# Latent attention: four row buffers, a later scatter, and a new order in slot 0

## Chip, core and metric

The kernel runs on one core of a Trainium2 chip. The metric is device time in microseconds of one execution. The kernel before took 1317.56 us (median of 3 runs, 1315.38 to 1326.54).

## The reference, cut to what matters

```python
x = x + 0.5 * ffn(layernorm(x))      # x: 16 x 256 tokens, 128 wide
x = x + attn(layernorm(x))           # 8 heads of queries, one shared key and value head
x = x + 0.5 * ffn(layernorm(x))      # the same weights as the first ffn
# ffn(x): x = x + mla(rmsnorm(x)): 16 heads of 8, keys and values from a latent of 64, rotary, causal softmax
#         x = x + moe(rmsnorm(x)): each token goes to one of 4 experts (argmax), hidden 512, relu
```

Everything is float32. The change touches the latent attention (mla), which runs twice, and the rows that it hands to the experts (moe).

## The kernel before

Five phases follow each other: latent attention, experts, multi-query attention, latent attention, experts. A latent attention phase (`mla_phase`) treats the 16 batch elements of 256 tokens one per step. Its order is written out by hand for each engine: a loop over steps i from -4 to 18, and in each step over six slots. A slot deals with one unit of the scores (`UNITS`: some heads of one 128-token tile), and holds small jobs of other batch elements (offsets such as i+3 or i-2), so that about seven elements are in the pipeline at once. Engines run in order and meet only through semaphores. "Element b" below is the batch element b.

What happens around the change, per step:

- TensorE (PE) in slot 0: `out_t(i-2)` (transposes of the normalised heads), the value products of i-1, `max_t(i)` (line 825, transposes of the row maxima), score bounds and plain scores of i+1, shifted scores of i-1. In slot 1: `wo(i-2)` (line 819, output projection), which needs `onT`, then `un_t`, `gate`, and so on. The plain scores give row maxima (DVE, line 661), the shifted scores the exponentials.
- ScalarE (ACT) in slot 0: `upper(i+2, 1)` (line 510) rounds the rotated keys `rot` into their high part, `copy_out("out_t")` (line 496) takes the heads into `onT`, `take_products` (line 515), then `mt_hi` (line 576), the high part of the maxima; last the exponentials of unit 4 (line 502).
- VectorE (DVE) in slot 0: `lower_maxima` (line 666) needs `mt_hi`; in slot 1 `add_attention(i-2)` (line 674) writes the sum into a row buffer.
- GpSimd (POOL) in slot 5: `scatter_rows(i-3)` (line 460: two indirect DMAs that write 256 finished rows to the experts' regions in HBM), `rotate(i+3, 1)` (line 419: the rotated keys), then `causal` (line 433: selections that zero what a query may not see, on the probabilities of unit 3). In slot 0: `lower(i+2, 1)` (line 425: the low part of the keys), then `causal` of unit 4; in slot 1 `causal` of unit 5, on which the value products of slot 3 wait.
- SyncE (SP) per step: `max_rows(i)`, two DMAs of the maxima's parts into the score operand `stack`; then `stack(i+2)`, four DMAs (line 369) of the queries' and keys' high and low parts, which wait for the shifted scores of i-1, `upper` and `lower`.

The rows of an element (norm, sum, input, number) stand in `rows[b % 2]`, two buffers. Four places wait until the scatter of element b-2 has landed before they write there or to `pos`: `number_rows`, `carry_input`, `add_attention` and `place`. The code of the old order on GpSimd:

```python
if s == 0 and ok(i + 2): lower(i + 2, 1)
...
if s == 5 and ok(i - 3): scatter_rows(i - 3)
...
if s == 5 and ok(i + 3): rotate(i + 3, 1)
...
if ok(i + off): causal(i + off, v)
```

Of the kernel before, what the change touches and what calls it, by code (L numbers as in the profile page):

```python
# [9 lines left out]
I32 = mybir.dt.int32  # L10
# [6 lines left out]
P = 128  # L17
# [164 lines left out]
PICK = 5  # L182
PLACE = 4
ROW = 8
HALF = 64
PLAIN_ROWS = 60
SHIFTED_ROWS = 62
# [58 lines left out]
def mla_phase(nc, T, S, base, L=None, A=None):  # L246
# [3 lines left out]
    with tiles:  # L250
# [30 lines left out]
        on = sb("on", [P, KT * MH, MD])  # L281
        onT = sb("onT", [D, SEQ])
        lshift = sb("lshift", [P, KT])
        rows = [sb(f"rows{n}", [P, KT, ROW_W]) for n in range(2)]
        square = sb("square", [P, KT, D])
        ss = sb("ss", [P, KT])
        g_veps = sb("g_veps", [P, KT])
# [38 lines left out]
        def ok(b):  # L326
            return 0 <= b < NB
# [63 lines left out]
        def _(pool):  # L391
# [51 lines left out]
                pool.tensor_tensor(g_rs[:, :], g_veps[:, :], T.neghalf[:, 0, 0:KT], ALU.pow).then_inc(S.g_rnorm, 1)  # L443

            def number_rows(b):
                if ok(b - 2):
                    pool.wait_ge(S.sorted[b % 2], scattered(b - 2))
                pool.iota(rows[b % 2][:, :, ROW_ID:ROW_W].bitcast(I32), [[P, KT], [0, ROW_W - ROW_ID]], base=b * SEQ,
                          channel_multiplier=1).then_inc(S.ids, 1)

            def scatter_rows(b):
                if L and b == 0:
                    pool.wait_ge(L.spare_rows, NE * 16)
                if L and b == NB - 1:
                    pool.wait_ge(L.spare_rows, 2 * NE * 16)
                pool.wait_ge(S.place, (n(b)) * PLACE)
                pool.wait_ge(S.xn, n(b))
                pool.wait_ge(S.ids, n(b))
                for k in range(KT):
                    pool.indirect_dma_start(out=T.sorted_rows[base // NB][:, :],  # L460
                                            out_offset=bass.IndirectOffsetOnAxis(ap=pos[b % 2][:, k:k + 1], axis=0),
                                            in_=rows[b % 2][:, k, :], in_offset=None).then_inc(S.sorted[b % 2], 16)

            if L:
                make_constants(pool, T, L)
# [1 line left out]
            for i in steps:  # L467
                for s in range(SLOTS):
                    if L and i == FIRST_STEP and s == SLOTS - 1:
                        make_buffers(pool, T, L)  # L470
                    if s == 0 and ok(i + 2):
                        lower(i + 2, 1)
                    if s == 3 and ok(i - 2):
                        gate_factors(i - 2)
                    if s == 4 and ok(i - 2):
                        number_rows(i - 2)
                    if s == 5 and ok(i - 3):
                        scatter_rows(i - 3)
                    if s == 2 and ok(i + 3):
                        latent_factors(i + 3)  # L480
                        rotate(i + 3, 0)
                    if s == 3 and ok(i + 3):
                        lower(i + 3, 0)
                    if s == 5 and ok(i + 3):
                        rotate(i + 3, 1)
                    if s == 4 and ok(i + 4):
                        scale_factors(i + 4)
                    off, v = SCORE_SLOTS[s]
                    if ok(i + off):
                        causal(i + off, v)  # L490

        @block.scalar
        def _(act):
# [31 lines left out]
            def squares(b):  # L525
                act.wait_ge(S.taken["wo"], n(b))
                act.wait_ge(S.g_veps, n(b - 1))
                for k in range(KT):
                    ins = act.activation(square[:, k, :], rows[b % 2][:, k, ROW_U:ROW_U + D], ACT.Square,
                                         accum_out=ss[:, k:k + 1])  # L530
                ins.then_inc(S.squares, 1)

            def carry_input(b):
                if ok(b - 2):
                    act.wait_ge(S.sorted[b % 2], scattered(b - 2))
                act.activation(rows[b % 2][:, :, ROW_X:ROW_X + D],
                               X[:, cols(b * SEQ, SEQ)].rearrange("p (k d) -> p k d", d=D), ACT.Copy)

            def norm_sums(b):
                act.wait_ge(S.g_rnorm, n(b))  # L540
                for k in range(KT):
                    ins = act.activation(rows[b % 2][:, k, ROW_XN:ROW_XN + D], rows[b % 2][:, k, ROW_U:ROW_U + D],
                                         ACT.Copy, scale=g_rs[:, k:k + 1])
                ins.then_inc(S.xn, 1)

# [3 lines left out]
            for i in steps:  # L549
                for s in range(SLOTS):  # L550
                    if L and i == FIRST_STEP + 1 and s == SLOTS - 1:
                        copy_marks(act, T, L, 2)
                    if s == 0 and ok(i + 2):
                        upper(i + 2, 1)
                    if s == 2 and ok(i - 2):
                        squares(i - 2)
                    if s == 3 and ok(i + 3):
                        norm_latents(i + 3)
                    if s == 3 and ok(i - 2):
                        carry_input(i - 2)  # L560
                    if s == 4 and ok(i - 2):
                        norm_sums(i - 2)
                    if s == 5 and ok(i - 2):
                        if L and i == 2:
                            act.wait_ge(L.rest, 2 * 16)
                        act.wait_ge(S.turn["gate"], n(i - 3))
                        copy_out("gate_t", i - 2, xgT[:, :], misc["gate_t"][:, 0:SEQ], scale=T.norm2[:, 0:1])
                    if s == 0 and ok(i - 2):
                        act.wait_ge(S.turn["wo"], n(i - 3))
                        copy_out("out_t", i - 2, onT[:, :], misc["out_t"][:, 0:SEQ])  # L570
                    if s in VALUE_SLOTS and ok(i + VALUE_SLOTS[s][0]):
                        take_products(i + VALUE_SLOTS[s][0], VALUE_SLOTS[s][1])
                    if s == 0 and ok(i):
                        act.wait_ge(S.turn["max_t"], n(i))
                        act.wait_ge(S.maxrow, (n(i) - 1) * MAXROW_DMAS)
                        act.activation(mt_hi[:, :], misc["max_t"][0:MH, 0:SEQ], ACT.Copy).then_inc(S.mt_hi, 1)
                    if s == 1 and ok(i + 3):
                        act.wait_ge(S.turn["q"], n(i + 2))
                        copy_out("un_t", i + 3, unT[:, :], misc["un_t"][:, 0:SEQ], scale=T.norm1[:, 0:1])
                    if s == 3 and ok(i + 3):  # L580
                        upper(i + 3, 0)
                    if s == 4 and ok(i + 3):
                        act.wait_ge(S.turn["v"], n(i + 1))
                        act.wait_ge(S.turn["k"], n(i + 1))
                        copy_out("latent_t", i + 3, latT[:, (i + 3) % 2, :], misc["latent_t"][0:LAT, 0:SEQ], ACT.Identity,
                                 scale=T.ln_g[:, 0:1], bias=T.ln_b[:, 0:1])
                    if s == 4 and ok(i + 2):
                        b = i + 2
                        act.wait_ge(S.ov_full[1], n(b - VA_BUFS))
                        if L and b == 0:  # L590
                            act.wait_ge(L.zeroed, 3)
                        blocks = va[b % VA_BUFS][:, :].rearrange("p (a c x) -> p a c x", c=3, x=VW)
                        copy_out("v", b, blocks[:, :, 0:3:2, 0:MD],
                                 misc["v"][:, 0:KT * D].rearrange("p (a c x) -> p a c x", c=2, x=MD))
                    off, v = SCORE_SLOTS[s]
                    if ok(i + off):
                        exponentials(i + off, v)

        @block.vector
        def _(dve):  # L600
# [67 lines left out]

            def add_attention(b):
                dve.wait_ge(S.turn["wo"], n(b))  # L670
                if ok(b - 2):
                    dve.wait_ge(S.sorted[b % 2], scattered(b - 2))
                for k in range(KT):
                    ins = dve.scalar_tensor_tensor(rows[b % 2][:, k, ROW_U:ROW_U + D], un[:, b % UN_RING, k, :],
                                                   ratio[:, b % UN_RING, k:k + 1], misc["wo"][:, k * D:(k + 1) * D],
                                                   op0=ALU.mult, op1=ALU.add)
                ins.then_inc(S.taken["wo"], 1)
# [72 lines left out]
        def _(pe):  # L750
            def turn(kind, b):
# [31 lines left out]
                elif kind == "gate_t":  # L783
                    pe.wait_ge(S.xn, n(b))
                    for k in range(KT):
                        ins = pe.transpose(bank[:, k * P:(k + 1) * P], rows[b % 2][:, k, ROW_XN:ROW_XN + D], T.ident[:, :])
                elif kind == "gate":
                    pe.wait_ge(S.taken["gate_t"], n(b))
                    if L and b == 0:
# [960 lines left out]
```

## Time and profile before

| | |
|---|---|
| median of 3 runs | 1317.56 us |
| profiled execution, its own time | 1335.96 us |
| its span, first to last instruction | 1334.2 us |
| mean granted TensorE clock (1.0 is 2.4 GHz, 0.5 is 1.2 GHz) | 0.881 |
| PE, DVE, ACT, POOL busy | 1114.5, 861.2, 689.0, 718.7 us |
| latent attention phases | 5 to 377 us, and 854 to 1222 us |

Durations come from the profiled execution. A busy share is an average over phases with different limits, so the steps of one phase are read on their own: "round" below is the time from one `max_t` on PE (the first matmul of line 825) to the next, one per step.

### The profile page before, as it was taken

The numbers are of one execution on the slowest core, as the hardware profiler recorded it, in microseconds if no ns is written. First come the engines' busy times: TensorE is split into PE (matmuls) and PEld (weight loads), VectorE is DVE, ScalarE is ACT, GpSimd is POOL, SyncE is SP. The second block draws the span as 40 slices with busy tenths as digits, with TensorE's granted clock in tenths as the row PEclk, the third lists the DMA queues.
The fourth block names the chain that finished last, engine by engine and source line by source line (L and its number), as shares of the span: only waits on it lengthen the run. The fifth ranks groups of instructions, "written<-read, shape, count | busy, mean of one in ns | idle before, by whom it ended". The sixth has DMA issues, their size and how long they took to land. (4 is left out here: it accounts for less than half of the span.)

```text
span 1334.2 us, 27733 instructions
## 1 busy us (share of the span) xinstructions
PE 1114.5 (84%) x8968; PEld 793.7 (59%) x8968; DVE 861.2 (65%) x2332; ACT 689.0 (52%) x1877; POOL 718.7 (54%) x1269
## 2 busy tenths in 40 slices
PE   3899999999739928888989889479999999982995
PEld 2566666666527717676767667346666666651674
DVE  4677677777324427999898998356877777732343
ACT  4256555566512207777777777224756556651221
POOL 6467767775514433434353443345777777652254
PEclk9689889989759969999999999756999899965998
DMA  5343342332144530000000000022232332301561
GB/s 143 89 113 117 94 127 69 74 84 59 39 174 171 205 83 5 1 1 0 0 0 0 0 1 1 0 64 66 67 91 59 78 91 62 88 27 69 213 224 68
DMA packets 52313, 97.29 MB, mean 73 GB/s; under 512 B 5664, under 2 KB 35816, under 8 KB 52192
## 3 DMA queue, kind: packets, MB, share of 16 engines
q1 hardware_dynamic: 45280, 77.53, 20.9%
q0 software_dynamic: 6912, 18.24, 3.7%
q8 instruction: 65, 1.06, 0.3%
q14 instruction: 56, 0.46, 0.1%
HBM read 36.49 MB, written 25.03 MB: 46 GB/s over the span
## 5 line engine op out<-in xcount | busy, mean ns | idle before, releaser
L502 ACT ACTIVATE mla_pr<-mla_st 128x512 f32<-128x512 f32 x384 | 207.4, 592 | 167.8 <-PE mla_st L840 167.4
L661 DVE TENSOR_REDUCE mla_mx<-mla_mxp 128x2 f32<-128x512 f32 (+1 forms) x384 | 246.5, 683 | 71.6 <-PE mla_mxp L864 68.6
L433 POOL TENSOR_SCALAR_AFFINE_SELECT mla_pr<-mla_pr 128x256 f32<-128x256 f32 (+1 forms) x384 | 180.3, 485 | 139.4 <-ACT mla_pr L502 134.4
L852 PE MATMUL mla_mxp<-neg,ident_bf 128*128 128x256 bf16 (+1 forms) x384 | 113.7, 349 | 20.1 <-DVE mla_mx L661 19.2
L1373 ACT ACTIVATE mqa_pr<-mqa_s,mqa_nmax 128x256 f32<-128x256 f32 x256 | 118.5, 472 | 12.9 <-DVE mqa_nmax L1457 11.7
L864 PE MATMUL mla_mxp<-stack 60*128 60x256 f32 (+1 forms) x1024 | 120.9, 340 | 0.0
L886 PE MATMUL mla_ov<-mla_pr,va 128*32 128x256 f32 (+1 forms) x2048 | 113.6, 370 | 4.5 <-POOL mla_pr L433 4.4
L864 PEld LDWEIGHTS mla_mxp<-stack 60*128 60x128 f32 x1024 | 82.8, 214 | 56.3 <-issue 48.4
L1466 DVE TENSOR_SCALAR mqa_pr<-mqa_pr,mqa_recs 128x256 f32<-128x256 f32 x256 | 112.1, 479 | 4.5
L1550 PE MATMUL mqa_ptp<-ident,mqa_pr 128*128 128x128 f32 x512 | 81.1, 281 | 36.8 <-DVE mqa_pt L1297 31.3
L840 PE MATMUL mla_st<-stack 62*128 62x256 f32 (+1 forms) x1024 | 101.2, 300 | 6.3 <-ACT mla_pr L502 6.3
L1081 DVE TENSOR_SCALAR moe_h<-moe_hp,moe_w 128x512 f32<-128x512 f32 x44 | 32.9, 748 | 106.3 <-PE moe_hp L1124 106.3
L1133 PEld LDWEIGHTS moe_yp<-moe_w,moe_h 128*128 128x128 f32 x704 | 87.5, 192 | 21.6 <-issue 21.6
L1550 PEld LDWEIGHTS mqa_ptp<-ident,mqa_pr 128*128 128x128 f32 x512 | 56.2, 141 | 70.3 <-DVE mqa_pr L1466 45.5
L1346 POOL TENSOR_TENSOR mqa_qst<-mqa_q_all,mqa_qst 64x512 fp32r<-64x512 f32 x64 | 81.6, 1276 | 28.6 <-ACT mqa_q_all L1385 28.6
L886 PEld LDWEIGHTS mla_ov<-mla_pr,va 128*32 128x32 f32 x2048 | 64.8, 122 | 45.3 <-issue 25.1
L1133 PE MATMUL moe_yp<-moe_w,moe_h 128*128 128x128 f32 x704 | 89.2, 275 | 0.0
L1124 PE MATMUL moe_hp<-moe_xT,moe_w 128*128 128x512 f32 x176 | 87.4, 621 | 1.6 <-DMA moe_w<-in_experts 1.6
L1457 DVE TENSOR_REDUCE mqa_nmax<-mqa_s 128x2 f32<-128x512 f32 x128 | 86.6, 677 | 2.4 <-PE mqa_s L1538 2.3
L840 PEld LDWEIGHTS mla_st<-stack 62*128 62x128 f32 x1024 | 82.5, 209 | 8.8 <-ACT mla_pr L502 3.6
L1024 ACT ACTIVATE moe_h<-moe_hp,moe_w 128x512 f32<-128x512 f32 x44 | 30.2, 687 | 107.5 <-PE moe_hp L1124 107.5
L1316 POOL TENSOR_SCALAR mqa_veps<-mqa_mv 128x2 f32<-128x2 f32 x16 | 3.1, 193 | 149.2 <-issue 132.7
(183 smaller groups left out, 2514.0 us busy)
## 6 DMA issues: line engine op xcount, KB each, us to landing
stack<-mla_parts SPq DMA_DIRECT2D x128, 256.0 KB, 4.5
moe_rows<-sorted_rows SPq DMA_DIRECT2D x22, 784.0 KB, 4.5
moe_w<-in_experts SPq DMA_DIRECT2D x22, 578.0 KB, 5.5
sorted_rows<-spare SPq DMA_DIRECT2D x8, 784.0 KB, 3.5
X<-middle SPq DMA_DIRECT2D x4, 512.0 KB, 6.0
sorted_rows<-mla_rows,mla_pos POOLq DMA_INDIRECT x64, 2.7
weights<-in_weights SPq DMA_DIRECT2D x1, 867.5 KB, 11.1
middle<-moe_o,moe_rows POOLq DMA_INDIRECT x44, 3.3
```

The lines of the kernel that those rows point to most:

```text
L433: ins = pool.affine_select(out=view, in_=view, compare_op=ALU.is_ge, fill=0.0, base=0, pattern=[[0, heads], [1, P]], channel_multiplier=-1)
L502: act.activation(pr[:, 2 * v + half, :], st[half][:, :], ACT.Exp, scale=MSCALE)\
L661: dve.tensor_reduce(mx[b % 2][:, t, half * HH + h:half * HH + h + heads], heads_of(mxp[half], v), AX.X, ALU.max, negate=True).then_inc(S.m ...
L840: ins = pe.matmul(st[half][:, m * size:(m + 1) * size], keys(buf, half, SHIFTED_ROWS, h + m, t0, P), queries(buf, half, SHIFTED_ROWS, h + ...
L852: pe.matmul(heads_of(mxp[half], v)[:, :, t * P:(t + 1) * P], T.ident_bf[:, :], T.neg[:, 0:heads, :], start=True, stop=False, skip_group_ch ...
L864: ins = pe.matmul(mxp[half][:, m * size:(m + 1) * size], queries(buf, half, PLAIN_ROWS, h + m, t * P, P), keys(buf, half, PLAIN_ROWS, h + ...
L886: ins = pe.matmul(ov[2 * VW * m:2 * VW * (m + 1), kt * P:SEQ], va[b % VA_BUFS][:, block_at:block_at + 2 * VW], pr[:, 2 * v + half, at:at + ...
L1124: pe.matmul(hp[q][:, :], w[c % W_BUFS][:, W_IN + q * P:W_IN + (q + 1) * P], xT[buf][:, :], start=True, stop=True)\
L1133: ins = pe.matmul(yp[buf][:, k * D:(k + 1) * D], h[q][:, k * P:(k + 1) * P], w[c % W_BUFS][:, W_OUT + q * D:W_OUT + (q + 1) * D], start=(q ...
L1373: ins = act.activation(pr[:, h % PR4, t, :], sp_[s][:, t * SEQ:(t + 1) * SEQ], ACT.Exp, bias=nmax[:, h, t:t + 1], accum_out=sums[:, h, t:t ...
L1466: ins = dve.tensor_scalar(pr[:, h % PR4, t, :], pr[:, h % PR4, t, :], recs[:, h, t:t + 1], None, ALU.mult)
L1550: ins = pe.transpose(ptp[:, at:at + P], pr[:, h % PR4, t, kt * P:(kt + 1) * P], T.ident[:, :])
```

## The change

- `PLACED = 4`: the row buffers become four, `rows[b % 4]`. `number_rows`, `carry_input` and `add_attention` wait for the scatter of b-4 instead of b-2; `place` still waits for that of b-2 (the two `pos` tiles stay), and `scatter_rows` itself now waits for it too.
- GpSimd: `lower(i+2, 1)` in slot 0 and `scatter_rows(i-3)` in slot 5 come behind the `causal` of their slot. In slot 5 the order is then rotate, causal, scatter; in slot 0 causal, lower.
- ScalarE, slot 0: `upper(i+2, 1)` comes behind `copy_out("out_t")`, `take_products` and `mt_hi`.

```diff
+PLACED = 4
...
-        rows = [sb(f"rows{n}", [P, KT, ROW_W]) for n in range(2)]
+        rows = [sb(f"rows{n}", [P, KT, ROW_W]) for n in range(PLACED)]
...  number_rows (and likewise carry_input, add_attention)
-                if ok(b - 2):
-                    pool.wait_ge(S.sorted[b % 2], scattered(b - 2))
-                pool.iota(rows[b % 2][:, :, ROW_ID:ROW_W].bitcast(I32), ...
+                if ok(b - PLACED):
+                    pool.wait_ge(S.sorted[b % 2], scattered(b - PLACED))
+                pool.iota(rows[b % PLACED][:, :, ROW_ID:ROW_W].bitcast(I32), ...
...  scatter_rows
+                if ok(b - 2):
+                    pool.wait_ge(S.sorted[b % 2], scattered(b - 2))
                 pool.wait_ge(S.place, (n(b)) * PLACE)
...  the loop on GpSimd
-                    if s == 0 and ok(i + 2):
-                        lower(i + 2, 1)
                     if s == 3 and ok(i - 2):
                         gate_factors(i - 2)
                     if s == 4 and ok(i - 2):
                         number_rows(i - 2)
-                    if s == 5 and ok(i - 3):
-                        scatter_rows(i - 3)
...
                     if ok(i + off):
                         causal(i + off, v)
+                    if s == 0 and ok(i + 2):
+                        lower(i + 2, 1)
+                    if s == 5 and ok(i - 3):
+                        scatter_rows(i - 3)
...  the loop on ScalarE
-                    if s == 0 and ok(i + 2):
-                        upper(i + 2, 1)
...
                         act.activation(mt_hi[:, :], misc["max_t"][0:MH, 0:SEQ], ACT.Copy).then_inc(S.mt_hi, 1)
+                    if s == 0 and ok(i + 2):
+                        upper(i + 2, 1)
```

## Rows read from the trace of the kernel before

**Rows 1.** Windows (us, busy per engine, PEclk, DMA): single rounds, then nine rounds of each phase.

```profile
107.12:123.67 16.55, 16.34 (x186) 11.59 (x183) 14.03 (x43) 11.30 (x29) 12.44 (x27) 1.00 0.43 117
...
142.32:165.07 22.75, 21.24 (x186) 14.25 (x183) 14.64 (x43) 11.81 (x31) 15.11 (x31) 0.77 0.37 105
...
165.07:183.50 18.43, 16.86 (x186) 11.69 (x182) 14.07 (x43) 11.71 (x31) 14.73 (x31) 1.00 0.43 123
...
123.67:305.64 181.97, 168.20 (x1643) 115.36 (x1639) 127.84 (x381) 105.63 (x279) 133.30 (x267) 0.90 0.35 94
...
970.02:1147.26 177.24, 163.92 (x1643) 113.46 (x1639) 128.56 (x381) 105.08 (x279) 133.10 (x267) 0.92 0.32 78
```

**Rows 2.** Waits of PE (us, times, longest), 100 to 300 us, then 960 to 1140.

```profile
PE mla_misc L819 <- ACT mla_onT L496: 9.5, 9, 1.2
...
PE mla_misc L819 <- ACT mla_onT L496: 9.2, 9, 1.1
```

**Rows 3.** Timeline (start, us, ..., [idle before <-releaser]) of PE, round with scatter.

```profile
167.34 0.68 PE L819 MATMUL mla_misc<-latent_weights,mla_onT 128*128 128x128 f32 x4 [1.00 <-ACT mla_onT L496]
```

**Rows 4.** Timeline of ACT in the same round.

```profile
163.37 1.08 ACT L502 ACTIVATE mla_pr<-mla_st 128x512 f32<-128x512 f32 x2 [0.77 <-PE mla_st L840]
...
166.51 0.42 ACT L510 ACTIVATE mla_parts<-mla_rot 128x256 fp32r<-128x256 f32 x1 [2.06 <-POOL mla_rot L419]
...
166.84 0.37 ACT L496 ACTIVATE mla_onT<-mla_misc 128x256 f32<-128x256 f32 x1
...
167.36 0.36 ACT L576 ACTIVATE mla_mt_hi<-mla_misc 16x256 fp32r<-16x256 f32 x1
```

**Rows 5.** Timeline of POOL, from one scatter to the next.

```profile
163.32 1.09 POOL L460 DMA_INDIRECT sorted_rows<-mla_rows,mla_pos  x1 [0.17 <-issue]
...
164.71 1.00 POOL L460 DMA_INDIRECT sorted_rows<-mla_rows,mla_pos  x1 [0.30 <-issue]
...
165.74 0.74 POOL L419 TENSOR_TENSOR mla_rot<-mla_t_cos,mla_t_sin 128x256 f32<-128x256 f32 x1
...
167.16 0.72 POOL L425 TENSOR_TENSOR mla_parts<-mla_rot,mla_parts 128x256 fp32r<-128x256 f32 x1
...
168.27 0.88 POOL L433 TENSOR_SCALAR_AFFINE_SELECT mla_pr<-mla_pr 128x256 f32<-128x256 f32 x2 [0.39 <-ACT mla_pr L502]
...
171.23 1.22 POOL L433 TENSOR_SCALAR_AFFINE_SELECT mla_pr<-mla_pr 128x512 f32<-128x512 f32 x2 [2.08 <-ACT mla_pr L502]
...
181.85 1.08 POOL L460 DMA_INDIRECT sorted_rows<-mla_rows,mla_pos  x1 [0.17 <-issue]
```

**Rows 6.** Timeline of ACT at the head of the round at 107.12, no scatter ahead.

```profile
106.27 0.42 ACT L510 ACTIVATE mla_parts<-mla_rot 128x256 fp32r<-128x256 f32 x1
```

**Rows 7.** Timeline of POOL in that round.

```profile
109.10 0.89 POOL L433 TENSOR_SCALAR_AFFINE_SELECT mla_pr<-mla_pr 128x256 f32<-128x256 f32 x2 [1.45 <-ACT mla_pr L502]
...
111.42 1.22 POOL L433 TENSOR_SCALAR_AFFINE_SELECT mla_pr<-mla_pr 128x512 f32<-128x512 f32 x2 [1.43 <-ACT mla_pr L502]
```

**Rows 8.** Timeline of PE and of SP in that round.

```profile
113.47 1.51 PE L886 MATMUL mla_ov<-mla_pr,va 128*32 128x256 f32 x32
...
110.82 2.61 SPq L369 DMA_DIRECT2D stack<-mla_parts  x4
```

**Rows 9.** Timeline of DVE: that round's sum, and the later round's norm_rows.

```profile
109.48 0.58 DVE L674 SCALAR_TENSOR_TENSOR mla_rows<-mla_un,mla_ratio,mla_misc 128x128 f32<-128x128 f32 x2
...
164.29 0.60 DVE L619 TENSOR_SCALAR mla_un<-X,mla_mv,mla_rs 128x128 f32<-128x128 f32 x2
```

**Rows 10.** Line 460, the scatter: duration of its issues, time to landing.

```profile
L460 POOL DMA_INDIRECT sorted_rows<-mla_rows,mla_pos x64: 957/976/1233, 122.0 to 1220.9; - x64
...
DMA to landing us min/median/max: 2.6/2.7/4.3
```

**Rows 11.** Windows: up to where the granted clock fell, and after.

```profile
143.50:147.50 4.00, 2.65 (x24) 1.98 (x23) 2.16 (x6) 2.52 (x7) 2.48 (x6) 1.00 0.29 104
...
147.50:157.50 10.00, 10.00 (x74) 6.53 (x72) 6.05 (x22) 4.39 (x13) 5.68 (x12) 0.50 0.64 169
```

More of the change, by code:

```diff
@@ L445, in number_rows @@
             def number_rows(b):
-                if ok(b - 2):
-                    pool.wait_ge(S.sorted[b % 2], scattered(b - 2))
-                pool.iota(rows[b % 2][:, :, ROW_ID:ROW_W].bitcast(I32), [[P, KT], [0, ROW_W - ROW_ID]], base=b * SEQ,
+                if ok(b - PLACED):
+                    pool.wait_ge(S.sorted[b % 2], scattered(b - PLACED))
+                pool.iota(rows[b % PLACED][:, :, ROW_ID:ROW_W].bitcast(I32), [[P, KT], [0, ROW_W - ROW_ID]], base=b * SEQ,
                           channel_multiplier=1).then_inc(S.ids, 1)
@@ L461, in scatter_rows @@
                                             out_offset=bass.IndirectOffsetOnAxis(ap=pos[b % 2][:, k:k + 1], axis=0),
-                                            in_=rows[b % 2][:, k, :], in_offset=None).then_inc(S.sorted[b % 2], 16)
+                                            in_=rows[b % PLACED][:, k, :], in_offset=None).then_inc(S.sorted[b % 2], 16)
             if L:
@@ L528, in squares @@
                 for k in range(KT):
-                    ins = act.activation(square[:, k, :], rows[b % 2][:, k, ROW_U:ROW_U + D], ACT.Square,
+                    ins = act.activation(square[:, k, :], rows[b % PLACED][:, k, ROW_U:ROW_U + D], ACT.Square,
                                          accum_out=ss[:, k:k + 1])
@@ L533, in carry_input @@
             def carry_input(b):
-                if ok(b - 2):
-                    act.wait_ge(S.sorted[b % 2], scattered(b - 2))
-                act.activation(rows[b % 2][:, :, ROW_X:ROW_X + D],
+                if ok(b - PLACED):
+                    act.wait_ge(S.sorted[b % 2], scattered(b - PLACED))
+                act.activation(rows[b % PLACED][:, :, ROW_X:ROW_X + D],
                                X[:, cols(b * SEQ, SEQ)].rearrange("p (k d) -> p k d", d=D), ACT.Copy)
@@ L541, in norm_sums @@
                 for k in range(KT):
-                    ins = act.activation(rows[b % 2][:, k, ROW_XN:ROW_XN + D], rows[b % 2][:, k, ROW_U:ROW_U + D],
+                    ins = act.activation(rows[b % PLACED][:, k, ROW_XN:ROW_XN + D], rows[b % PLACED][:, k, ROW_U:ROW_U + D],
                                          ACT.Copy, scale=g_rs[:, k:k + 1])
@@ L670, in add_attention @@
                 dve.wait_ge(S.turn["wo"], n(b))
-                if ok(b - 2):
-                    dve.wait_ge(S.sorted[b % 2], scattered(b - 2))
+                if ok(b - PLACED):
+                    dve.wait_ge(S.sorted[b % 2], scattered(b - PLACED))
                 for k in range(KT):
-                    ins = dve.scalar_tensor_tensor(rows[b % 2][:, k, ROW_U:ROW_U + D], un[:, b % UN_RING, k, :],
+                    ins = dve.scalar_tensor_tensor(rows[b % PLACED][:, k, ROW_U:ROW_U + D], un[:, b % UN_RING, k, :],
                                                    ratio[:, b % UN_RING, k:k + 1], misc["wo"][:, k * D:(k + 1) * D],
@@ L785, in turn @@
                     for k in range(KT):
-                        ins = pe.transpose(bank[:, k * P:(k + 1) * P], rows[b % 2][:, k, ROW_XN:ROW_XN + D], T.ident[:, :])
+                        ins = pe.transpose(bank[:, k * P:(k + 1) * P], rows[b % PLACED][:, k, ROW_XN:ROW_XN + D], T.ident[:, :])
                 elif kind == "gate":
```

## The prediction

> **What bounds the kernel now.** I read the windows of single rounds first, because the page's shares mix five phases. Of nine full rounds in each attention phase, three kinds stand in [rows 1]: the round at 107.12 takes 16.55 us, the one at 165.07 18.43, the one at 142.32 22.75. PE is busy in 16.34 of the first, so 16.55 is nearly what PE's own work takes at the full clock. All thirteen small jobs already run in that round; what it lacks is a scatter ahead of it, since the first scatter comes at its end. So the other rounds hold 1.88 us of waiting, and those at a lower clock more.
>
> The waits say which: line 819, the output projection, waits for `onT` from ACT nine times in each phase, about 1.0 us each [rows 2, 3]. ACT's timeline shows why [rows 4]: its exponentials end at 164.45, then it idles 2.06 us until 166.51 for `rot` from POOL, with `upper` at the head of its slot 0, and takes the heads only at 166.84 and the maxima at 167.36. POOL's timeline ends the chain [rows 5]: from 163.15 to 165.71 it issues the two scatters, and `rotate` stands behind them at 165.74. In the round without a scatter `upper` starts at 106.27 without idling [rows 6]. The chain is scatter, `rotate`, `upper`, `onT`, projection; DVE's maxima, and with them PE's next bounds, come late by the same stall.
>
> A second cost hangs on it. The granted clock falls from 1.0 (2.4 GHz) to 0.5 (1.2 GHz) at 147.5, just after a stretch of 4.0 us in which PE was busy for only 2.65, and stays there for 10 us in which PE never idles [rows 11]. The stalled stretch is in it.
>
> **The change part by part.** *Scatter behind the selection, slot 5.* Removed from ahead of `rotate`: two issues of 1.09 and 1.00 us with pauses of 0.17 and 0.30, 2.56 us [rows 5]. `rot` is then ready at about 163.9 instead of 166.5, before ACT has finished its exponentials at 164.45, so the 2.06 us of idling go. What the round then takes I read from the round that has no scatter ahead: 16.55, a saving of 1.88 per round. It is the nearest row, as every other job is in it. From below the saving could be just the 1.0 us of visible idling [rows 3]; from above the 1.88 plus what the clock gives back.
>
> *What the scatter meets in its new place.* Behind it on POOL stand `causal` of unit 4, `lower`, `causal` of unit 5, then the factors of the next element. POOL's whole turn is 18.53 us from scatter to scatter, less waits of 0.39 and 2.08: 16.06 us of work [rows 5]. That fits into 16.55 with 0.49 to spare. Locally: in the round without a scatter POOL idles 1.45 and 1.43 ahead of those two selections [rows 7], 2.88 in all, into which 2.56 go. `lower` only changes places within the stretch. If that cover is gone, PE feels it after another 0.83: the selection of unit 5 ends at 112.64, its value products start at 113.47 [rows 7, 8]. I cost it at nothing, with an upper bound of 0.3 us a round, 5 us in all, should each pair take its longest issue (1.23, against the median 0.98 [rows 10]) and the late selection meet PE.
>
> *The scatter's DMAs.* They leave 3 us later relative to `rotate` and land 2.7 us after issue, 4.3 at most [rows 10]. SP's queue keeps its order; its two small DMAs of the maxima now go out beside the scatter, but the scores that use them come just ahead of the value products at 113.47, some 5 us after the maxima, and the four of `stack` still wait for the scores at 110.82 [rows 8]. Nothing.
>
> *`upper` behind the maxima on ACT.* 0.33 us (166.51 to 166.84) leave the way of `onT` and `mt_hi`. With `rot` early this buys nothing more, since 16.55 was reached with the old order; its work is to keep ACT from idling should `rot` be late. Queued behind it are the exponentials of unit 4, for which ACT idles in that round anyway. Who waits for `upper`: `lower` and SP's first `stack` DMA, wanted at 110.82, some 2.5 us after its new place. Nothing.
>
> *`lower` behind the selection.* Its 0.72 us [rows 5] move from about 107 to about 111 us, where SP wants it for the third of its DMAs, near 112. If it were late, `stack` would be, and that is used a whole round later. Nothing.
>
> *Four row buffers.* Without them the move would bring a wait: `add_attention` writes at 109.48 [rows 9], while the scatter of two elements earlier would leave POOL only then and land 2.6 us after. With four it waits for one issued two rounds earlier. The new wait in `scatter_rows` and the old one in `place` name the scatter of two rounds back, 30 us earlier: nothing, on POOL and DVE alike.
>
> **The sum.** The eighteen rounds take 181.97 + 177.24 = 359.21 us [rows 1]. At 18.43 each they would take 331.7, so low clock costs 27.5. At 16.55 each they take 297.9: the stall is worth 33.8, stall and low clock together 61.3. The profiled execution of 1335.96 would become 1274.7. The median of the runs is 18.4 below that execution, and I can't see why: if all of the difference is low clock that those runs lack, the gain left is 42.9, if none of it is, 61.3. That makes 1274.7 or 1256.3 for the median; I take the middle, **1265**.
>
> Whether low clock goes with the stall is the choice that weighs most. For it: in the round without a stall, at 107.12, the clock is 1.00 [rows 1], and it fell right after the stretch in [rows 11]. The Trainium skill, page "TensorE: Matmul & The Clock Gate", section on HAM oscillation, puts the fall down to long idle gaps, as in waits on DMA, longer than any stall here; by that rule the stall is not what brings the clock down, and the falls would stay. The next section there, on psum-queue depth-cycling, lets short idling between groups do it; by that one they go with the stall. The row speaks for the second, and the first is a rival.
>
> **Rivals.** *The stall goes, the low clock stays.* The rounds at low clock keep their extra, the gain is 33.8: 1283.8. For it: the round at 165.07 has the same stall and a clock of 1.00 [rows 1], so the stall alone doesn't decide. Against: the round without it. This is what the page's first rule gives.
>
> *POOL becomes the bound.* It has 0.49 us to spare. If issues or selections grow by about 1.4 us in their new company, the round is near 17.5, the gain of the stall halves to 17 us, and half the low clock stays: about 1287 to 1293.
>
> *Slower: the scatter itself stretches.* In its new place it delays the selections on which PE's value products of slot 3 wait. The turn of POOL passes 18.43 when a pair costs 2.4 us more than its 2.56; at 3 us more the round is 19.06, and eighteen rounds lose 11.3 us: 1329. For it: POOL has no other slack. Against: the issues were 0.96 to 1.23 in all 64 cases, and 1.00 even beside `norm_rows` on DVE at 164.29 [rows 5, 9, 10]. The Trainium skill, page "SBUF — State Buffer", warns that DVE in its two-port modes, `tensor_scalar` among the operations, keeps GpSimd from writing descriptors for the whole instruction. By that rule the neighbours of the scatter matter; the trace, with 1.00 beside 0.96, does not show it here, and the new neighbours on DVE are the maxima, not `norm_rows`.
>
> *Nothing changes.* PE waits at line 819 for something else, such as the maxima of DVE, and the round stays at 18.43: 1317. Against it is the whole round at 107.12.
>
> **Chances.** Forecast 0.62; low clock stays 0.20; POOL bound 0.08; nothing 0.05; slower 0.05. About 1% is what a measurement of this kernel can tell from no change. Faster by more than 1%: the first three, 0.90; within 1% 0.05; slower 0.05. The range starts at 1251, 5 us under the larger gain, since the shorter rounds at each phase's end also lose some waiting on the maxima; it ends at 1288, the first rival with 4 of the 5 us that the scatter's place may cost. It leaves out the last three cases.
>
> **What would show it.** Right: rounds between 16.4 and 16.9 us; no wait of line 819 for `onT`; ACT not idle for `rot`; POOL's `rotate` ahead of the scatter, and its waits shrunk from 2.47 to about 0.5 a round; no wait of DVE's line 674 for a scatter; a granted clock of 1.0 through most of both phases. Wrong: PE waiting for POOL at line 886, or PEclk of 0.5 in every second round as before.

## The result, and the profile after

The changed kernel takes 1262.43 us (median of 4 runs, 1256.95 to 1268.83), against 1321.2 for the kernel before in the same count of runs: a ratio of 0.9558, interval 0.9492 to 0.9624. The forecast was 1265 in a range of 1251 to 1288. The profiled execution went from 1335.96 to 1268.83 us, 67.1 less.

Windows of the kernel after, as in [rows 1] (start and end, length, busy us and instruction counts of PE, of PE's weight loads, DVE, ACT and POOL, granted clock, DMA share, GB/s): one round, nine rounds of each phase, and the round that follows the nine of the first phase.

```profile
156.55:173.13 16.58, 16.33 (x186) 11.59 (x182) 14.20 (x43) 11.87 (x31) 14.78 (x30) 1.00 0.50 140
...
123.41:272.77 149.36, 147.15 (x1642) 104.37 (x1638) 126.66 (x381) 106.87 (x279) 130.96 (x265) 1.00 0.42 113
935.54:1084.76 149.22, 147.06 (x1642) 104.31 (x1638) 126.46 (x381) 106.88 (x279) 130.81 (x265) 1.00 0.37 92
272.77:287.55 14.78, 13.56 (x170) 9.31 (x167) 11.19 (x28) 10.23 (x26) 9.40 (x18) 1.00 0.42 103
```

The eighteen rounds take 298.58 us where [rows 1] had 359.21, and the granted clock is 1.00 through all of them; PE is busy in 147 of 149 us of each phase. ACT at the head of slot 0, for [rows 4]:

```profile
154.85 1.08 ACT L505 ACTIVATE mla_pr<-mla_st 128x512 f32<-128x512 f32 x2 [0.77 <-PE mla_st L843]
155.82 0.39 ACT L499 ACTIVATE mla_onT<-mla_misc 128x256 f32<-128x256 f32 x1
156.69 0.38 ACT L518 ACTIVATE mla_ot<-mla_ov 128x256 f32<-128x256 f32 x1 [0.48 <-PE mla_ov L889]
156.97 0.37 ACT L577 ACTIVATE mla_mt_hi<-mla_misc 16x256 fp32r<-16x256 f32 x1
157.25 0.40 ACT L513 ACTIVATE mla_parts<-mla_rot 128x256 fp32r<-128x256 f32 x1
```

`onT` follows the exponentials at once, and `upper` (line 513) has no idle time ahead of it. POOL, for [rows 5]:

```profile
154.66 0.72 POOL L420 TENSOR_TENSOR mla_rot<-mla_t_cos,mla_t_sin 128x256 f32<-128x256 f32 x1
155.52 0.89 POOL L434 TENSOR_SCALAR_AFFINE_SELECT mla_pr<-mla_pr 128x256 f32<-128x256 f32 x2
156.82 1.09 POOL L463 DMA_INDIRECT sorted_rows<-mla_rows,mla_pos  x1 [0.41 <-issue]
158.21 0.96 POOL L463 DMA_INDIRECT sorted_rows<-mla_rows,mla_pos  x1 [0.31 <-issue]
159.18 0.77 POOL L434 TENSOR_SCALAR_AFFINE_SELECT mla_pr<-mla_pr 128x256 f32<-128x256 f32 x2
159.91 0.73 POOL L426 TENSOR_TENSOR mla_parts<-mla_rot,mla_parts 128x256 fp32r<-128x256 f32 x1
160.86 1.22 POOL L434 TENSOR_SCALAR_AFFINE_SELECT mla_pr<-mla_pr 128x512 f32<-128x512 f32 x2 [0.22 <-ACT mla_pr L505]
```

`rot` is done at 155.38, while ACT still computes exponentials; the issues take 1.09 and 0.96 us (1.09 and 1.00 in [rows 5]), and of the waits of 0.39 and 2.08 there 0.22 is left. On PE the projection follows the scores without a wait:

```profile
157.43 0.40 PE L843 MATMUL mla_st<-stack 62*128 62x256 f32 x4
157.75 0.71 PE L822 MATMUL mla_misc<-latent_weights,mla_onT 128*128 128x128 f32 x4
```

DVE's wait for the maxima's high part fell from 2.87 us (first line, the kernel before) to 0.90. The sum stands at 158.92 without a wait, while the scatter leaves POOL only at 159.17:

```profile
167.75 0.41 DVE L666 TENSOR_TENSOR mla_mt_lo<-mla_misc,mla_mt_hi 16x256 fp32r<-16x256 f32 x1 [2.87 <-ACT mla_mt_hi L576]
...
157.38 0.41 DVE L669 TENSOR_TENSOR mla_mt_lo<-mla_misc,mla_mt_hi 16x256 fp32r<-16x256 f32 x1 [0.90 <-ACT mla_mt_hi L577]
...
158.92 0.58 DVE L677 SCALAR_TENSOR_TENSOR mla_rows<-mla_un,mla_ratio,mla_misc 128x128 f32<-128x128 f32 x2
```

### The profile page after: what moved, and what is told of

It reads as the page before. It is cut to its first block and busy times, and to the rows that moved or that the text cites. A ratio compares the mean times of both kernels' runs of the same rounds, so it can differ in the third digit from the quotient of the medians.

```text
span 1267.0 us, 27756 instructions
## 1 busy us (share of the span) xinstructions
PE 1069.6 (84%) x8968; PEld 770.1 (61%) x8968; DVE 859.8 (68%) x2332; ACT 691.7 (55%) x1877; POOL 716.1 (57%) x1269
## 5 line engine op out<-in xcount | busy, mean ns | idle before, releaser
L855 PE MATMUL mla_mxp<-neg,ident_bf 128*128 128x256 bf16 (+1 forms) x384 | 107.4, 333 | 15.9 <-DVE mla_mx L664 14.9
L867 PE MATMUL mla_mxp<-stack 60*128 60x256 f32 (+1 forms) x1024 | 114.5, 325 | 0.0
L889 PE MATMUL mla_ov<-mla_pr,va 128*32 128x256 f32 (+1 forms) x2048 | 105.8, 351 | 4.8 <-POOL mla_pr L434 4.7
L867 PEld LDWEIGHTS mla_mxp<-stack 60*128 60x128 f32 x1024 | 77.4, 200 | 50.7 <-issue 41.4
L843 PE MATMUL mla_st<-stack 62*128 62x256 f32 (+1 forms) x1024 | 95.4, 286 | 6.3 <-ACT mla_pr L505 6.3
L889 PEld LDWEIGHTS mla_ov<-mla_pr,va 128*32 128x32 f32 x2048 | 61.9, 116 | 40.4 <-issue 17.0
L463 POOL DMA_INDIRECT sorted_rows<-mla_rows,mla_pos x64 | 65.2, 1018 | 36.6 <-issue 36.6
```

What stands on the lines that cost most here:

```text
L843: ins = pe.matmul(st[half][:, m * size:(m + 1) * size], keys(buf, half, SHIFTED_ROWS, h + m, t0, P), queries(buf, half, SHIFTED_ROWS, h + ...
L855: pe.matmul(heads_of(mxp[half], v)[:, :, t * P:(t + 1) * P], T.ident_bf[:, :], T.neg[:, 0:heads, :], start=True, stop=False, skip_group_ch ...
L867: ins = pe.matmul(mxp[half][:, m * size:(m + 1) * size], queries(buf, half, PLAIN_ROWS, h + m, t * P, P), keys(buf, half, PLAIN_ROWS, h + ...
L889: ins = pe.matmul(ov[2 * VW * m:2 * VW * (m + 1), kt * P:SEQ], va[b % VA_BUFS][:, block_at:block_at + 2 * VW], pr[:, 2 * v + half, at:at + ...
```

## The experiments

The change has three parts: ACT's order, POOL's order, the four buffers. Five of the eight runs take them apart, three put a load in their place. POOL's order holds two moves, the scatter's and `lower`'s, and no run takes these two apart. Times are medians; the kernel before had 1322.19 us beside the runs of ACT's order alone, POOL's order with the buffers, two buffers and the full load on ACT, and 1323.68 beside the other four. The ratios are those on record; they can differ by up to 0.4% from the quotient of the medians.

| kernel | us | ratio to before | interval |
|---|---|---|---|
| all three parts | 1262.43 | 0.9558 | 0.9492 to 0.9624 |
| POOL's order and buffers | 1262.26 | 0.9506 | 0.9457 to 0.9554 |
| ACT's order and buffers | 1262.21 | 0.9535 | 0.9455 to 0.9615 |
| ACT's order alone | 1270.17 | 0.957 | 0.9518 to 0.9622 |
| buffers alone | 1323.1 | 1.0008 | 0.9963 to 1.0053 |
| ACT's and POOL's order, two buffers | 1340.31 | 1.0122 | 1.0079 to 1.0164 |
| all, ACT loaded so that PE waits as before | 1324.47 | 1.002 | 0.9975 to 1.0065 |
| all, ACT loaded with less | 1306.62 | 0.9886 | 0.9786 to 0.9987 |
| all, POOL loaded | 1273.28 | 0.9636 | 0.9556 to 0.9715 |

**ACT's order alone.**

```diff
-                    if s == 0 and ok(i + 2):
-                        upper(i + 2, 1)          # ahead of onT
...                      # behind mt_hi
+                    if s == 0 and ok(i + 2):
+                        upper(i + 2, 1)
```

> The kernel before with one edit: upper(i+2, 1) behind the maxima on ACT; scatter ahead of rotate and two row buffers as before. Theory (the chain is scatter, rotate, upper, onT, projection, and any link that is cut frees PE): onT no longer stands behind upper, the wait of line 819 goes, rounds of 16.6 to 17.0 us; the sum on DVE waits about 0.9 us a round for the scatter two elements back, of which PE sees 0.2; low clock mostly gone; 1265 to 1285 us. Rival (only the scatter's move frees the round): rounds stay near 18.4 us, 1310 to 1325.

Measured: 1270.17 us. The rounds alternate, 16.55 to 16.7 us and 17.3 to 19.2. The theory holds: cutting the chain at ACT is enough to free the projection, and the scatter may stay ahead of `rotate`. What is left is a wait that I had sized wrongly. It is longer (1.1 to 1.9 us on DVE in every second round, not 0.9 in each), and PE sees 0.4 to 1.35 us of it, not 0.2, at the latent product (line 764). One such round, first DVE, then PE, then the nine rounds of each phase:

```profile
139.78 0.73 DVE L674 SCALAR_TENSOR_TENSOR mla_rows<-mla_un,mla_ratio,mla_misc 128x128 f32<-128x128 f32 x2 [1.30 <-DMA sorted_rows<-mla_rows,mla_pos]
```

```profile
140.56 0.66 PE L764 MATMUL mla_misc<-latent_weights,mla_unT 128*128 128x64 f32 x4 [0.73 <-DVE mla_rows L674]
```

```profile
119.41:275.29 155.88, 149.75 (x1643) 105.89 (x1639) 126.36 (x381) 107.01 (x279) 131.38 (x267) 0.99 0.41 109
938.34:1091.79 153.45, 148.30 (x1643) 105.14 (x1639) 125.53 (x381) 106.89 (x279) 131.22 (x267) 1.00 0.36 90
```

The latent product shares its PSUM bank with the projection (`BANK`: both 2), so it waits until `add_attention` has read the projection, and that waits for a landing scatter.

**POOL's order and the buffers, ACT as before.** The edit is the reverse on ACT:

```diff
+                    if s == 0 and ok(i + 2):
+                        upper(i + 2, 1)          # ahead of onT again
...                      # behind mt_hi
-                    if s == 0 and ok(i + 2):
-                        upper(i + 2, 1)
```

> The changed kernel with ACT's old order: upper ahead of onT. Theory: rot is there before the exponentials end, so upper costs its 0.33 us at most, in ACT's idle time; rounds of 16.6 us, the time of the changed kernel (1262) within 0.5%. Rival (ACT's order carries the gain): the 2 us of idling for rot come back in part, rounds of 17 us or more, 1275 to 1300.

Measured: 1262.26 us, nine rounds in 149.37 and 149.28 us at a clock of 1.00. The theory holds; with `rot` early, ACT's order is worth nothing that these runs can tell.

**ACT's order and the buffers, POOL as before.**

```diff
-                    if s == 5 and ok(i - 3):     # behind causal; likewise lower
-                        scatter_rows(i - 3)
...                      # ahead of rotate, as before
+                    if s == 5 and ok(i - 3):
+                        scatter_rows(i - 3)
```

> The changed kernel with POOL's old order (scatter ahead of rotate, lower ahead of the selection): ACT's new order and four buffers alone. Theory (what the run with ACT's order alone still lost was the wait of the sum for the scatter): every round 16.6 us, no wait at the latent product, 1262 us within 0.6%. Rival (a late rot costs something that ACT's order does not hide): rounds of 17 us and more, 1270 to 1290.

Measured: 1262.21 us. The nine rounds, and ACT in one of them:

```profile
123.22:272.78 149.56, 148.45 (x1643) 105.06 (x1639) 125.95 (x381) 106.96 (x279) 131.20 (x267) 1.00 0.43 114
935.81:1085.15 149.34, 148.56 (x1642) 105.10 (x1639) 125.75 (x381) 106.97 (x279) 131.02 (x267) 1.00 0.37 93
```

```profile
158.05 0.42 ACT L513 ACTIVATE mla_parts<-mla_rot 128x256 fp32r<-128x256 f32 x1 [0.78 <-POOL mla_rot L420]
```

ACT still idles 0.78 us for the late `rot`, but nothing that PE needs soon stands behind it. With four buffers either order frees PE; the two are alternatives, not summands.

**The buffers alone.** The edit is `PLACED = 4` with its waits, in the kernel before.

> The kernel before with four row buffers alone, both old orders. Theory: no wait for a landing stood there before, so nothing changes: rounds of 18.4 us, 1322 within 1%. Rival (the buffers are worth something by themselves): 1300 or less.

Measured: 1323.1 us, ratio 1.0008, and the old wait in full (waits of PE, 110 to 300 us):

```profile
PE mla_misc L822 <- ACT mla_onT L499: 9.4, 9, 1.2
```

**Both orders with two buffers.**

```diff
-PLACED = 4
+PLACED = 2
```

> The changed kernel with PLACED = 2. Theory: the sum on DVE (line 677) waits about 1.9 us a round until the scatter of two elements back has landed, the maxima behind it are late by 1.7, PE waits about 1.2 us for them at its bounds; rounds of 17.8, 1284 us, up to 1300 if low clock comes back. Rival (the landing is hidden, the extra buffers do nothing): rounds of 16.6, 1262 us.

Measured: 1340.31 us, 1.2% slower than before the change. The wait on DVE came as expected, 1.92 us; PE again meets it at the latent product, not at the bounds. DVE and PE in a round of the second phase, the waits of PE in the first (120 to 315 us), then the nine rounds of each phase:

```profile
987.03 0.60 DVE L677 SCALAR_TENSOR_TENSOR mla_rows<-mla_un,mla_ratio,mla_misc 128x128 f32<-128x128 f32 x2 [1.92 <-DMA sorted_rows<-mla_rows,mla_pos]
```

```profile
987.69 0.55 PE L767 MATMUL mla_misc<-latent_weights,mla_unT 128*128 128x64 f32 x3 [1.41 <-DVE mla_rows L677]
```

```profile
PE mla_misc L767 <- DVE mla_rows L677: 21.9, 9, 4.4
```

```profile
122.63:313.81 191.18, 168.70 (x1643) 115.86 (x1639) 131.14 (x381) 108.24 (x279) 132.75 (x265) 0.87 0.33 88
982.68:1150.91 168.23, 153.66 (x1643) 107.98 (x1639) 128.35 (x381) 107.65 (x279) 131.62 (x265) 0.96 0.33 81
```

In the second phase PE waits 1.4 us in every round, in the first up to 4.4, longest in the first four rounds with a scatter ahead. Those are the steps in which SP also stores spare rows to HBM (line 378), and a scatter took up to 5.3 us to land there against a median of 2.7; that the stores delay it is a likely reason, not a shown one.

**ACT loaded, so that PE waits as before.** Three copies stand ahead of `onT`:

```diff
+                    if s == 0 and 4 <= i <= 12:              # ahead of onT
+                        for j, w in enumerate((960, 960, 960)):
+                            act.activation(spin[:, j, 0:w], T.latent_weights[:, 0:w], ACT.Copy)
```

> The changed kernel with three copies of 128x960 into a scratch tile on ACT ahead of onT, in steps 4 to 12 of both phases: some 2.4 us, so that the projection on PE waits about 1.0 us as before the change, with the scatter, POOL and the buffers as changed. Theory (low clock hangs on PE's stall): rounds of about 18.4, and the granted clock falls again in a third to a half of them: 1262 + 34 + 10 to 27, 1305 to 1325 us. Rival (low clock came with the scatter's old place, or not from the stall at all): rounds of 18.4 at a clock of 1.0, 1296 us.

Measured: 1324.47 us, the whole gain gone, with the scatter and the buffers in their new places. One wait on PE (1.2 us, against 1.0 in [rows 3]), and the nine rounds of each phase:

```profile
182.11 0.68 PE L826 MATMUL mla_misc<-latent_weights,mla_onT 128*128 128x128 f32 x4 [1.21 <-ACT mla_onT L500]
```

```profile
117.00:298.43 181.43, 166.37 (x1642) 115.05 (x1639) 129.58 (x381) 127.81 (x307) 132.56 (x265) 0.91 0.35 93
960.86:1139.63 178.77, 163.69 (x1642) 113.15 (x1639) 128.79 (x381) 127.89 (x307) 132.28 (x265) 0.92 0.31 76
```

That makes 360.2 us in eighteen rounds at a clock of 0.91 and 0.92, as [rows 1] had 359.21 at 0.90 and 0.92. Low clock came back with PE's wait, while the scatter kept its new place.

**ACT loaded with less.** The same with `(960, 960, 256)`.

> As the run with three copies on ACT, but 960, 960 and 256 columns: some 2.1 us, PE's wait at the projection about 0.6 us instead of 1.2. Theory A (low clock needs a stall as long as before): rounds of 17.7 at clock 1.0, 1262 + 20 = 1282. Theory B (any stall in that place brings it): low clock in a third of the rounds or more, 1290 to 1305.

Measured: 1306.62 us, just over theory B; against the kernel before, the interval only just leaves out no change. Waits of PE from 120 to 280 us, then the nine rounds of each phase:

```profile
PE mla_misc L826 <- ACT mla_onT L500: 4.9, 8, 0.6
```

```profile
117.18:292.49 175.31, 165.16 (x1642) 113.28 (x1639) 128.70 (x381) 123.02 (x307) 132.36 (x265) 0.91 0.36 96
952.83:1125.28 172.45, 162.20 (x1642) 111.50 (x1639) 128.47 (x381) 122.92 (x307) 132.11 (x265) 0.93 0.32 79
```

Half the wait still brings a clock of 0.5 into six of the eighteen rounds; a round at full clock takes 18.03 us, not 17.7, as the late maxima also hold PE's bounds. PE is busy for 16.86 of such a round, so it idles 1.2 us in all, of which 0.6 is the wait at the projection.

**POOL loaded.**

```diff
+                    if s == 5 and 3 <= i <= 11:              # behind the scatter
+                        for j in range(2):
+                            pool.tensor_tensor(spin[:, j, :], T.cos, T.sin, ALU.add)
```

> The changed kernel with two additions of 128x256 (0.7 us each) on POOL behind the scatter, steps 3 to 11 of both phases. Theory of the prediction (POOL's work of 16.06 us leaves 0.49 of the round): 17.46 us of work make rounds of about 17.4, 1262 + 15 = 1277, and PE waits for POOL's selections at line 889 or for what follows from them. Rival (POOL's waits hide it all): rounds of 16.6, 1262.

Measured: 1273.28 us. One round, the nine of the second phase, and the waits of PE from 120 to 280 us:

```profile
139.13:156.28 17.15, 16.48 (x186) 11.86 (x182) 14.65 (x43) 11.87 (x31) 15.99 (x32) 1.00 0.48 136
...
930.73:1085.16 154.43, 148.26 (x1642) 106.62 (x1639) 130.50 (x381) 106.78 (x279) 142.13 (x283) 1.00 0.36 88
```

```profile
PE mla_ov L893 <- POOL mla_pr L435: 3.3, 9, 0.7
PE mla_misc L784 <- ACT mla_latT L503: 1.8, 8, 0.3
```

POOL is now the bound: in the round shown it waits for no other engine. PE waits for it at the value products, the line that the prediction named (886 there), but in eight of the nine cases at those of slot 0 and not of slot 3. The load took 1.41 us a round, so POOL's own turn is 17.15 - 1.41 = 15.74, and the changed kernel leaves it 0.84 us of 16.58.

## Why the prediction was right, point by point

- **The chain.** Right. `rot` early or `onT` ahead of `upper` frees PE, and the buffers do nothing by themselves (the five runs above). One sign of being right did not hold throughout: behind the nine rounds of the first phase, at 318.70, the sum on DVE waited 4.75 us once for a scatter to land.
- **The size of a round.** 16.55 was read from the round that had no scatter ahead; 16.59 on average came out, 60.6 us off eighteen rounds against the 61.3 of the sum.
- **Low clock goes with the stall.** Right, with 27.5 of the 61.3 us on it. The loads on ACT show it: with a wait of 1.2 or 0.6 us at the projection (1.8 or 1.2 us of idle PE in the whole round) the falls came back, in nine and six of the eighteen rounds. The Trainium skill, "TensorE: Matmul & The Clock Gate", section on HAM oscillation, lets the clock fall after long idle gaps. The next section, on psum-queue depth-cycling, lets short idling between groups of matmuls do it; with waits as short as these, the second fits the trace better.
- **ACT's order.** Worth nothing once `rot` is early: right. Incomplete in that the step did not price it alone: alone it brings most of the gain, and with the buffers all of it.
- **Buffers.** The wait that they avoid is real. The prediction gave it no price, and the 1284 to 1300 us that I expected of two buffers were too low: 1340.31 came out, a loss of 1.2%. I saw the wait on DVE, but not that PE's latent product stands behind the sum through the shared bank.
- **POOL's slack.** 0.49 us was too small; the loaded run measures 0.84. The 16.06 of work in [rows 5] took short pauses for work. The issue that the prediction set beside `norm_rows` on DVE (164.71) overlaps it for only 0.18 us, so that row says little on the rival of a longer scatter; the issues of 1.09 and 0.96 us after the change say more.
- **The rest of 67.1.** The rounds behind the nine had 17.05 and 14.78 us in the first phase, 15.44 and 19.24 in the second; all four are 14.76 to 14.79 now. That is 7.4 us, of which the prediction allowed 5 and counted none; the remainder is -0.9.
- **From the profiled run to the median.** The step that was wrong in size: I took half of the 18.4 us between them as low clock that other runs lack, and forecast a gain of 52.6. The medians moved by 58.8, but their interval (50 to 67 us) does not tell 52.6 from 61.3. A trace does. The run with the buffers alone has the old stall, and its profiled execution took 1314.47 us, 21.5 less than that of before; its eighteen rounds still take 360.4 us:

```profile
117.26:297.54 180.28, 166.78 (x1642) 114.98 (x1638) 128.04 (x381) 105.36 (x279) 132.94 (x267) 0.91 0.35 95
950.30:1130.40 180.10, 166.79 (x1643) 114.98 (x1639) 127.93 (x381) 105.34 (x279) 132.75 (x267) 0.91 0.31 77
```

So a faster run does not lack the low clock of these rounds. What it lacks lies outside them, 10.5 us of it in the first round of each phase (17.60 and 17.37 us, against 22.73 in both before). The profiled execution of before was longer than any of the 26 later runs of that kernel (1311.5 to 1335.85). That the time came out within 2.6 us of the forecast is in part luck: the gain was 6.2 us larger than forecast, and 3.6 of these went into the higher median of the kernel before.

## What to carry to other kernels

Look for a round in the trace that already lacks the suspected cost; it prices the change better than a sum of instructions. An operation that may be late belongs behind the work that others wait for, in the order of its own engine: with four buffers, that was worth as much as making it early. When work moves later, ask which buffers it still holds, and follow the semaphores of those, shared PSUM banks among them, to the engine that is the bound.

## What the runs showed of the hardware

Short waits on PE can cost more than their length: waits of 0.6 to 1.2 us at the projection, once a round, came with stretches at 1.2 GHz that added 23 to 28 us in eighteen rounds (their sum less eighteen rounds at full clock: 347.8 - 324.5 with the smaller load, 359.2 - 331.7 before the change). Not every short wait did this. With ACT's order alone PE waited 0.4 to 1.35 us at the latent product in eight rounds, and the clock stayed at 1.00 in all but one. With POOL loaded PE idled 0.7 us in every round (17.15 less 16.48), and the clock stayed at 1.00 in all eighteen.

The place of the wait does not settle it: with two buffers PE waited at the same latent product, 1.4 us in every round of the second phase instead of in every second round, and the clock fell in four of the nine rounds (to a mean of 0.91). What tells these cases apart, the place, the length or how often the wait comes, no run here separates.
